# Norm and query projection ahead of the key and value tiles, low-rank products between them

**Profile.** The page is one execution under the profiler, slowest core; times in us unless marked ns, Lnnn a source line. Parts: engine busy times, 40 slices in busy tenths (PEclk is TensorE's granted clock), DMA queues, the critical chain, the costliest instruction groups (busy, mean ns, idle before and its releaser), DMA issues.

```text
span 914.5 us, 18147 instructions
## 1 busy us (share of the span) xinstructions
PE 839.1 (92%) x6736; PEld 730.0 (80%) x6736; DVE 650.8 (71%) x1272; ACT 531.0 (58%) x889; POOL 473.5 (52%) x544
## 2 busy tenths in 40 slices
PE   5893899999999999999999999999978698779997
PEld 5782788888888889889889988888856487658886
DVE  5873478677867877687687777677896736976555
ACT  2464566666666666576676676666775156742232
POOL 5452338676765753676586675333331522346225
PEclk9997899999999999999999999999998799979999
DMA  9839976877788595667879758762850125004301
GB/s 302 187 122 313 259 213 192 238 210 233 222 230 226 156 234 144 189 193 206 243 210 256 208 160 249 198 170 56 210 148 25 48 95 182 2 1 165 111 1 47
DMA packets 81996, 156.71 MB, mean 171 GB/s; under 512 B 13042, under 2 KB 21234, under 8 KB 81778
## 3 DMA queue, kind: packets, MB, share of 16 engines
q1 hardware_dynamic: 78452, 149.25, 56.8%
q10 hardware_dynamic: 3456, 6.29, 1.9%
HBM read 83.15 MB, written 22.02 MB: 115 GB/s over the span
## 4 chain that ended last, share of the span: by engine, by line
PE 65%; DVE 12%; DMA 6%; POOL 6%; SPq 5%; issue 4%; ACT 2%; ACTq 0%; POOLq 0%; DVEq 0%
PE ps L733 9%; PE ps L721 5%; PE ps L702 5%; PE ps L703 5%; PE ps L704 5%; PE ps L692 5%; PE ps L693 5%; PE ps L694 5%; DMA craw<-in_ctxT 4%; PE ps L751 4%; SPq L383 3%; PE ps L752 2%; DVE sm L1208 2%; DVE ptlo L1219 2%; PE ps L799 2%
## 5 line engine op out<-in xcount | busy, mean ns | idle before, releaser
L956 ACT CAST pthi<-ps 128x512 f16<-128x512 f32 x256 | 146.0, 587 | 124.5 <-PE ps L733 124.4
L515 POOL TENSOR_TENSOR clo<-craw,chi 128x512 fp32r<-128x512 f32 x124 | 162.2, 1329 | 107.6 <-DVE chi L1106 104.0
L1219 DVE TENSOR_TENSOR ptlo<-ps,pthi 128x512 f16<-128x512 f32 x256 | 168.8, 683 | 15.7 <-ACT pthi L956 14.4
L702 PE MATMUL ps<-whi,chi 128*128 128x256 f32 x512 | 150.7, 294 | 6.0 <-DVE rest L1194 3.9
L733 PE MATMUL ps<-ident,sm 128*128 128x128 f32 x1024 | 137.5, 276 | 16.1 <-DVE ptlo L1219 12.5
L733 PEld LDWEIGHTS ps<-ident,sm 128*128 128x128 f32 x1024 | 119.2, 142 | 39.7 <-DVE ptlo L1219 9.9
L950 ACT ACTIVATE sm<-sm,nb 128x1024 f32<-128x1024 f32 x128 | 147.2, 1150 | 0.6
L703 PE MATMUL ps<-whi,clo 128*128 128x256 f32 x512 | 145.8, 285 | 0.0
L704 PE MATMUL ps<-wlo,chi 128*128 128x256 f32 x512 | 145.7, 285 | 0.0
L1208 DVE CUSTOM_DVE_ANT_0 sm<-ps,mbias 128x1024 f32<-128x1024 f32 x64 | 78.3, 1223 | 59.9 <-PE ps L721 59.2
L692 PE MATMUL ps<-chi,whi 128*128 128x512 f32 x256 | 106.5, 416 | 8.7 <-DVE clo L1142 8.5
(11 more groups left out here) (172 smaller groups left out, 1826.5 us busy)
## 6 DMA issues: line engine op xcount, KB each, us to landing
kst<-kparts SPq DMA_DIRECT2D x384, 128.0 KB, 3.5
craw<-in_ctxT SPq DMA_DIRECT2D x128, 256.0 KB, 4.7
lora_scratch<-x_sb ACTq DMA_DIRECT2D x24, 256.0 KB, 4.6
x_sb<-in_fqT SPq DMA_DIRECT2D x24, 256.0 KB, 3.1
x_sb<-in_fsT SPq DMA_DIRECT2D x24, 256.0 KB, 3.6
x_sb<-lora_scratch SPq DMA_DIRECT2D x24, 256.0 KB, 5.1
w_scratch<-f_hi SPq DMA_DIRECT2D x24, 256.0 KB, 2.2
w_scratch<-x_sb SPq DMA_DIRECT2D x24, 256.0 KB, 2.9
```

Of the source, the lines that this page charges most:

```text
L515: nc.gpsimd.tensor_tensor(clo[:, g % 2, k], craw[:, g % 2, k], chi[:, g % 2, k].bitcast(F32), ALU.subtract).then_inc(s_c_lo, 1)
L702: nc.tensor.matmul(out_ap, chi[:, buf, kk, ksl(q)], whi[:, 1, kk], start=(kk == 0), stop=False)
L956: nc.scalar.copy(pthi[:, n % PTR], ps[:, 4 + n % TB].rearrange("p (y q) -> p y q", y=4)).then_inc(pt_hi, 1)
L1219: nc.vector.tensor_tensor(ptlo[:, n % PTR], ps[:, 4 + n % TB].rearrange("p (y q) -> p y q", y=4), pthi[:, n % PTR], ALU.subtract).then_inc ...
```

**Starting point.**

| what | value |
|---|---|
| median of 3 runs | 916.45 us (913.59 to 918.54) |
| profiled execution, its own time | 916.27 us |
| span of the profiled execution | 914.5 us |
| TensorE matmul busy (PE) | 839.1 us, 92% |
| VectorE, ScalarE, GpSimd busy | 71%, 58%, 52% |
| share of TensorE in the chain that ended last | 65% |

**Computes.**

```python
x = x + _L0_xattn_ref(_layernorm(x), ctx, ctx, mask, Wq, bq, Wk, bk, Wv, bv, Wo, bo)   # x (4,128,512), ctx (4,2048,512)
x = x + _L0_attn_ref(_layernorm(x), ...)
x = x + _L0_ffn_ref(_layernorm(x), qweights, scales, biases, lora_a, lora_b, ...)
...
    qh = _split_heads(q @ Wq.T + bq)          # in _L0_xattn_ref, 16 heads of 32
    kh = _split_heads(k @ Wk.T + bk)
    vh = _split_heads(v @ Wv.T + bv)
...
    w = _dequant(q, scale)                    # in _L0_ffn_ref
    lora = einsum('btr,or->bto', einsum('btd,rd->btr', x, la), lb)   # the kernel forms lb @ la and adds it to w
```

**Patch.** The loads of the tokens and of the query weights come first on SyncE's queue. Norm, transposes and all four query products run before any key or value tile, and the query weights use the second context buffer (`craw`, `chi`, `clo`), whose own first load follows the query products. SyncE stores the queries at once, waits for that store, and stacks them before the first step. The low-rank products stand one a step at steps -28 to -5, ahead of the tile pieces, and SyncE issues their stores instead of ScalarE. The low parts of the first context chunk and of the first value weights go from VectorE to GpSimd. Steps of the dequantised weights shift a little, and the mask shares memory with the scores.

```diff
-WSTEP = [8 + 13 * j // 2 if j < NW // 2 else 107 + 7 * (j - NW // 2) for j in range(NW)]
-LSTEP = [2 * j // 3 - 17 for j in range(NW)]
-QSTEP = -20
+WSTEP = [4 + 7 * j if j < NW // 2 else 107 + 7 * (j - NW // 2) for j in range(NW)]
+LSTEP = [j - 28 for j in range(NW)]
...
+            sp.dma_start(x_sb[:], x.rearrange("(b p) d -> p b d", p=P)).then_inc(s_x, 16)
+            sp.dma_start(craw[:, 1], wview(wqT)).then_inc(s_wq, 16)
...
+            sp.wait_ge(s_q, KD)
+            for k in range(KD):
+                ctx_load(1, k)
+            q_store = q_dram.rearrange("s (m p) t -> p s m t", p=P)
+            sp.wait_ge(s_qh, KD)
+            sp.wait_ge(s_ql, KD)
+            for part in range(2):
+                sp.dma_start(q_store[:, part], qparts[:, part].bitcast(F32)).then_inc(q_out, 16)
+            sp.wait_ge(q_out, 32)
...
+            def lora_store(j):
+                sp.wait_ge(l_ev, j + 1)
+                sp.dma_start(l_dram[j], x_sb[:, j % 4]).then_inc(l_out[j % 4], 16)
...
+            stack_queries(0)
             for n in range(-NG - AHEAD, NT):
...
                             made = tile_step(NTILE * i + KTILE[h // 4, 2 * half + 1]) + 2
-                            if i == 0:
-                                made = max(made, QSTEP + 9 + 2 * h + half)
                             if max(free, made) == n:
                                 stack_keys(i, h, half)
...
                 for j in range(NW):
+                    if n == LSTEP[j] + 2:
+                        lora_store(j)
...
+            pe.wait_ge(s_id, 5)
+            pe.wait_ge(s_xn, 1)
+            for k in range(KD):
+                for b in range(B):
+                    mm = nc.tensor.transpose(ps[:, k, ksl(b)], xn0[:, b, ksl(k)], ident[:])
+                mm.then_inc(s_t0, 1)
+
+            pe.wait_ge(s_wq_lo, 1)
+            pe.wait_ge(s_t0l, KD)
...
+            for m in range(KD):
+                split_product(ps[:, 4 + m], [(chi[:, 1, k, ksl(m)], clo[:, 1, k, ksl(m)], xnT_hi[:, k], xnT_lo[:, k])
+                                             for k in range(KD)], s_q)
...
+                    if m >= 2:
+                        pe.wait_ge(kv_lo, m - 1)
+                    else:
+                        pe.wait_ge(s_qh, KD)
+                        pe.wait_ge(s_ql, KD)
...
-                act.wait_ge(l_ev, j + 1)
-                act.dma_start(l_dram[j], x_sb[:, j % 4]).then_inc(l_out[j % 4], 16)
```

More of the change, by code:

```diff
@@ L175, in build @@
         vh[0] = sb("vh_even", [P, S2 // P, HI, VW], BF16, st1)
-        kparts = sb("kparts", [P, 2, 2, S2], F32R, st1)
         st0 = ExitStack()
-        wq_raw = sb("wq_raw", [P, KD, D], F32, st0)
-        wq_hi = sb("wq_hi", [P, KD, D], F32R, st0)
         xnT_hi = sb("xnT_hi", [P, KD, D], F32R, st0)
@@ L182, in build @@
         st0.close()
-        st0 = ExitStack()
-        wq_lo = sb("wq_lo", [P, KD, D], F32R, st0)
-        st0.close()
+        kparts = sb("kparts", [P, 2, 2, S2], F32R, st1)
         kst = sb("kst", [P, KSLOTS, S2], F32R, st1)
@@ L198, in build @@
         sm = sb("sm", [P, 2, S2], F32, st1)
-        st0 = ExitStack()
-        mraw = sb("mraw", [P, S2], I32, st0)
-        st0.close()
         pthi = sb("pthi", [P, PTR, 4, P], F16, st1)
@@ L213, in build @@
         xn0 = sm[:, 0, :].rearrange("p (b d) -> p b d", b=B)
+        mraw = sm[:, 1, :].bitcast(I32)
         wraw1 = x_sb[:].rearrange("p b d -> p (b d)").rearrange("p (a k o) -> p a k o", a=2, k=KD)
@@ L262, in build @@
         s_w_hi, s_w_lo = sem("kv_weights_hi"), sem("kv_weights_lo")
-        s_w_lo1, s_c_lo0, s_bk = sem("first_v_weights_lo"), sem("first_ctx_lo"), sem("k_bias_loaded")
         s_c = [[sem("ctx_loaded%d_%d" % (n, k)) for k in range(KD)] for n in range(2)]
@@ L325, in _, with load_kv_weights @@
         def _(sp):
+            sp.dma_start(x_sb[:], x.rearrange("(b p) d -> p b d", p=P)).then_inc(s_x, 16)
+            sp.dma_start(craw[:, 1], wview(wqT)).then_inc(s_wq, 16)
+            sp.dma_start(b_q[:], bq).then_inc(s_cst, 16)
+            def load_kv_weights(p, into):
+                for a, w in enumerate((wkT, wvT)):
+                    sp.dma_start(into[:, a], wview(w)[:, :, 256 * p:256 * p + 256]).then_inc(s_w[a], 16)
             def ctx_load(g, k):
@@ L336, in ctx_load @@
                              ).then_inc(s_c[g % 2][k], 16)
-            sp.dma_start(wraw[:, 0], wview(wkT)[:, :, 0:256]).then_inc(s_w[0], 16)
             for k in range(KD):
                 ctx_load(0, k)
[L341 to L347, removed]
+            load_kv_weights(0, wraw)
+            sp.dma_start(b_k[:, :, 0:2], bk.rearrange("p (a m) -> p a m", a=2)).then_inc(s_cst, 16)
             sp.dma_start(b_v[:], bv).then_inc(s_cst, 16)
@@ L352, in _ @@
             sp.dma_start(be_f[:], f_beta).then_inc(s_cst, 16)
[L353 to L365, removed]
+            sp.dma_start(mraw, mask).then_inc(s_m, 16)
+            for t, src in enumerate((f_la, f_lbT)):
+                for quad in range(4):
+                    sp.dma_start(lora_raw[32 * quad:32 * quad + 32, t], src.rearrange("f r d -> r f d")).then_inc(w_lora, 16)
+            sp.wait_ge(s_q, KD)
[7 more added lines that the diff above has]
+            sp.wait_ge(q_out, 32)
             def stack_queries(q):
@@ L398, in ffn_chunk_load @@
                 if j == NW // 2:
-                    sp.wait_ge(s_w_lo, 3)
+                    sp.wait_ge(s_w_lo, 4)
                 wait(sp, w_out[j % 2], 32 * (j // 2))
@@ L417, in _ @@
                             ctx_load(g, k)
[L418 to L424, removed]
                 for i in range(max(0, n // NG), min(NI, n // NG + 2)):
@@ L434, in _ @@
                 for q in range(1, 2 * NI):
-                    if n == max(QSTEP + 14, 16 * (q - 1) - 7):
+                    if n == max(-NG, 16 * (q - 1) - 7):
                         stack_queries(q)
                 for j in range(NW):
+                    if n == LSTEP[j] + 2:
+                        lora_store(j)
                     if n == WSTEP[j] - 6:
@@ L444, in _ @@
                         sp.wait_ge(w_out[par], 32 * (NW // 4))
-                    for a, w in enumerate((wkT, wvT)):
-                        sp.dma_start(wraw1[:, a], wview(w)[:, :, 256:512]).then_inc(s_w[a], 16)
+                    load_kv_weights(1, wraw1)
                 if n == WSTEP[NW - 1] + 4:
@@ L489, in _ @@
             pool.wait_ge(s_tab, 7)
-            pool.wait_ge(s_w_hi, 1)
-            nc.gpsimd.tensor_tensor(wlo[:, 0], wraw[:, 0], whi[:, 0].bitcast(F32), ALU.subtract).then_inc(s_w_lo, 1)
             nc.gpsimd.memset(vh[0][:, :, :, 3 * HD:VW], 1.0).then_inc(s_id, 1)
@@ L504, in _, with kv_weights_lo @@
                                     pattern=[[HD, 4]], channel_multiplier=-1).then_inc(s_id, 1)
-            def kv_weights_lo(a):
-                pool.wait_ge(s_w_hi, 2 + a + 1)
-                nc.gpsimd.tensor_tensor(wlo[:, a], wraw1[:, a], whi[:, a].bitcast(F32), ALU.subtract).then_inc(s_w_lo, 1)
+            pool.wait_ge(s_wq_hi, 1)
+            pool.wait_ge(s_wq_hi, 1)
+            nc.gpsimd.tensor_tensor(clo[:, 1], craw[:, 1], chi[:, 1].bitcast(F32), ALU.subtract).then_inc(s_wq_lo, 1)
+            def kv_weights_lo(p, a, source):
+                pool.wait_ge(s_w_hi, 2 * p + a + 1)
+                nc.gpsimd.tensor_tensor(wlo[:, a], source[:, a], whi[:, a].bitcast(F32), ALU.subtract).then_inc(s_w_lo, 1)
             def ctx_lo(g):
@@ L545, in ffn_low @@
                                         ALU.subtract).then_inc(w_lo, 1)
+            kv_weights_lo(0, 0, wraw)
+            ctx_lo(0)
+            kv_weights_lo(0, 1, wraw)
             ctx_lo(1)
@@ L551, in _ @@
                         low_part(m)
-                if n == tile_step(4 * NTILE - 3) + 1:
-                    kv_weights_lo(0)
                 if n == tile_step(4 * NTILE - 1) + 1:
[L555 to L558, removed]
+                    kv_weights_lo(1, 0, wraw1)
+                    kv_weights_lo(1, 1, wraw1)
                 for g in range(2, NKC * NI):
@@ L682, in kv_part @@
                 if k == 0:
[L684 to L688, removed]
+                    if m >= 2:
[3 more added lines that the diff above has]
+                        pe.wait_ge(s_ql, KD)
+                    if m % (4 * NTILE) in (0, 1):
+                        pe.wait_ge(s_w_lo, 2 * (i // 4) + m % (4 * NTILE) + 1)
                 if kind == "k":
                     if opens:
-                        ctx_ready(g, k)
+                        pe.wait_ge(s_c_lo, KD * g + k + 1)
                     nc.tensor.matmul(bank, whi[:, 0, k, ksl(t)], chi[:, buf, k], start=(k == 0), stop=False)
@@ L700, in kv_part @@
                         if opens and a == 0:
-                            ctx_ready(g, kk)
+                            pe.wait_ge(s_c_lo, KD * g + kk + 1)
                         nc.tensor.matmul(out_ap, chi[:, buf, kk, ksl(q)], whi[:, 1, kk], start=(kk == 0), stop=False)
@@ L711, in score @@
```

(102 more changed lines are left out.)

**Forecast.** TensorE was taken to bound both versions from about 130 us; start losses of 21.5, about 9 and about 6 us make 36.5 against 31 before, 5 us more: 921.5 us, 8 times in 10 between 906 and 935 us.

**After the run.** New time over old: 1.0068, so slower.

The changed kernel takes 922.5 us (median of 8 runs, 918.3 to 927.17) against 916.68 us for the kernel before (8 runs). The ratio is 1.0068, with a 95% interval of 1.0045 to 1.0091: slower by 0.7%. The profiled execution has a span of 919.7 us against 914.5 us.

A forecast was written before the change was run, and what follows sets the result against it.

The forecast's parts named there:

- The serial start: Before the first key tile: norm, transposes, low parts and query matmuls run serially; 21.5 us lost by about 35.5 us.
- the 2 us set aside for a low clock: In the serial start: 2 us added to the 11 us of 48 query matmuls for a low clock after idling.
- The crowded SyncE queue behind it: Behind the serial start: SyncE's crowded queue delays low-rank stores and ScalarE's copies, about 9 us, then about 6 more.
- The first crowd: After the query store: six query and twelve key stacks precede low-rank stores; ScalarE's fifth low-rank copy and tiles wait, about 9 us.
- The second crowd: Later in SyncE's queue: the second burst of twelve key stacks costs about 6 us more.
- The way to the other side: Start: queue keeps up, stores hide under tiles, 24.5 us lost against 31, about 910 us; faster by over 0.5%: 0.28.
- Bound by TensorE alike from 130 us on: From about 130 us on: TensorE bounds both versions, so only its lost time at the start counts.

**Why the prediction was right in time and wrong in its reasons.**

The forecast was 921.5 us and the measured time 922.5 us, slower as forecast, yet most of the account behind it fell. That the time was met was luck: the forecast took the new front for about 12 us slower than it is, and left out 13.4 us that two other parts of the diff cost, and these errors cancelled. The new front means here the early norm and query projection with their early store, and the early, spread low-rank products whose stores SyncE issues.

**Main cause.** Two lesser parts of the diff make the kernel slower. The first is that the steps of the dequantised feed-forward weights, which are made and stored in chunks, start four steps earlier: SyncE's queue reaches the store of a chunk before GpSimd has finished it, waits there (19.1 us between 105 and 160 us, 4.6 us before the change), and issues key stacks (the DMA copies that set finished keys in place for the scores) and context loads late. Putting the old steps back brought the changed kernel from 922.5 to 914.29 us, and moving only the stores four steps later in the queue brought it to 913.79 us. The second is that the key weights of the second half of the heads are converted two tiles later, which stops TensorE for 3.94 us at 336 us; putting this back alone gave 917.13 us. With both put back the kernel took 909.15 us, 7.4 us faster than the one before. Each part alone in the kernel before made it slower, to 922.65 and 924.77 us.

**The serial start (forecast 21.5 us lost by the first key tile at 35.5 us): right.** TensorE was busy for 18.7 of the first 40 us, so 21.3 us were lost, all of them before the first key tile started at 36.09 us. Single terms were off and evened out (norm 11.7 us in place of 9.5, transposes 3.7 in place of 2.9, low parts 1.5 in place of 3), and the 2 us set aside for a low clock during the query products were not needed: from the second on these started 0.23 us apart.

**The crowded SyncE queue behind it (forecast 15 us more): this is the step that failed, its first half altogether, its second in size.** The prediction said that the queue, after waiting for the query store, would issue six query stacks and twelve key stacks before any low-rank store, that a low-rank copy of ScalarE would wait for such a store and hold up the tiles queued behind it by about 9 us, and that a second run of twelve key stacks would cost about 6 us more. Between 40 and 110 us TensorE lost only 5.5 us of 70, where the kernel before lost 18.0 (first line after, second line before):

```profile
40.00:110.00 70.00, 64.51 (x402) 56.29 (x400) 36.77 (x55) 46.22 (x82) 33.58 (x28) 0.98 0.80 252
40.00:110.00 70.00, 52.03 (x269) 43.74 (x268) 38.84 (x50) 37.19 (x65) 27.25 (x19) 0.89 0.70 219
```

The first crowd did not form. The queue did wait 8.6 us for the query store, but behind it stood only three issues of query stacks, not six; the first low-rank stores went out at 50.5 us, ahead of all key stacks, and these came in threes between stores and context loads until 82 us. The second crowd did form, as the prediction described it. Nine key stacks in a row kept the next low-rank store back until 88.85 us, two copies of ScalarE then waited for stores, and a value tile queued behind them stopped TensorE for 3.2 us, its longest wait in that time and about half of the 6 us forecast (SyncE's queue, ScalarE and TensorE, kernel after):

```profile
82.03 6.78 SPq L377 DMA_DIRECT2D kst<-kparts  x9
88.85 0.59 SPq L389 DMA_DIRECT2D lora_scratch<-x_sb  x1
...
91.42 0.59 ACT L960 COPY x_sb<-ps 128x512 f32<-128x512 f32 x1 [3.60 <-DMA lora_scratch<-x_sb]
95.39 0.59 ACT L960 COPY x_sb<-ps 128x512 f32<-128x512 f32 x1 [2.86 <-DMA lora_scratch<-x_sb]
...
97.24 0.39 PE L693 MATMUL ps<-whi,chi 128*128 128x256 f32 x1 [3.22 <-DVE rest L1151]
```

Before, TensorE waited 11.8 us at once for the stacked queries; after, it never waited for them:

```profile
PE ps L721 <- DMA qst<-q_scratch: 11.8, 1, 11.8
```

**The way to the other side (910 us if the queue keeps up): this is what the front does, as far as the time goes.** With the two lesser parts put back the kernel took 909.15 us. The lost time alone does not account for it: in the changed kernel TensorE lost 26.8 us up to 110 us against 31.2 us before, 4.4 us less, while the first head came 8.45 us earlier. Its granted clock from 40 to 110 us was 0.98 against 0.89 before, a difference that the prediction did not count; how much of the gain it makes is not shown.

**Bound by TensorE alike from 130 us on, so only the start counts: wrong.** This sentence hid the rest of the diff. TensorE lost 5.7 us between 110 and 160 us (3.2 of it after 130 us) and 3.9 us between 335 and 345 us, and nothing in either stretch before the change. After the second stop it also ran at a lower granted clock for a while, so that the next head came 5.75 us later for 3.94 us of idling. The diff held the shifted steps and the moved weight conversion, and the prediction priced neither.

**What stays open.** Which part of the front brings its 7.4 us, early queries, spread low-rank products, their stores on another queue, or a smaller part such as low parts moved to GpSimd, was not taken apart by a run. The trace only shows that the wait for stacked queries is gone. Late key weights alone cost the kernel before 8.2 us, of which the step in its trace explains 5.76 us.

**What to carry to other kernels.**

A queue that waits at one transfer issues nothing behind it, so one early wait delays everything that follows in its program: place a store where its data are surely finished, and look for such waits in the queue's own list as well as in the engines'. When a diff moves a large part, read its small parts with the same care: here two shifts of a few steps cost 13.4 us together, more than the 7.4 us that the whole reordering gained. Compare the start of one repeated instruction in both traces: it shows at once where time is won and lost, and whether a total is a sum of parts that cancel.

**What the runs showed of the hardware.**

After the stop of 3.94 us at 336 us TensorE's granted clock was 0.50 from 340 to 343 us and 1.00 again from 344 us on. Its matmuls of 512 columns started 0.43 us apart at the low clock, and start 0.23 us apart at full clock, so they took nearly twice as long; the two levels are 1.2 and 2.4 GHz. TensorE in order of time after that stop, kernel after:

```profile
340.94 0.63 PE L685 MATMUL ps<-clo,whi 128*128 128x512 f32 x1
341.37 0.63 PE L683 MATMUL ps<-chi,whi 128*128 128x512 f32 x1
341.80 0.63 PE L684 MATMUL ps<-chi,wlo 128*128 128x512 f32 x1
...
345.49 0.40 PE L685 MATMUL ps<-clo,whi 128*128 128x512 f32 x1
345.72 0.40 PE L683 MATMUL ps<-chi,whi 128*128 128x512 f32 x1
```

So this stop on TensorE cost half as much again as its length: 5.75 us at the next head for 3.94 us of idling. The same stop in the kernel before with late key weights, again 3.94 us, cost 5.76 us. The Trainium skill, "TensorE: Matmul & The Clock Gate", section "Wait — 56ns, not 53.3ns?", gives 426.7 ns from start to start at 512 columns while the array is cold and 215.7 ns once warm. The trace agrees for the cold array with 0.43 us; for the warm one it has 0.23 us, some 6% more.
